# First attention of a four-layer transformer: another order of ScalarE's work, and two tiles in other PSUM banks

## The diff under test

ScalarE's step is reordered. Before: `take_sum`, copy of `oT` (pair three back), copy of `pT`, once per item the modulation and the cut of `hT`, rounding of q, rounding of k, copy of `v`, both exponential pairs. After: copy of `pT`, modulation, rounding of q, exponentials of head 0, rounding of k, exponentials of head 1, copy of `oT` (now of the pair two back), copy of `v`, cut of `hT`, `take_sum`. The projection of `v` goes to the second half of the bank of `o` (`v_ps`) instead of a bank of q and k, is issued ahead of q and k, has a semaphore of its own, and waits for the copies of `v` and `oT`. The row transposes go to the last 128 columns of the two banks of `pT` (`ht_ps`), one step earlier. On VectorE, `normalise` and `row_stats` move behind the rests of q and k. `take_sum`, the residual and `row_stats` come one step earlier in the pipeline.

```diff
--- before.py
+++ after.py
@@ -434,12 +434,13 @@
         rec = sb("rec", [P, 2, 2, NT])
         qk_ps = k.banks[0:2]
         s_ps, pT_ps = k.banks[2:4], k.banks[4:6]
-        o_ps, y_ps = k.banks[6], k.banks[7]
+        o_ps, v_ps, y_ps = k.banks[6][:, 0:T], k.banks[6][:, T:2 * T], k.banks[7]
+        ht_ps = k.psum.rearrange("p (b c) -> p b c", b=8)[:, 4:6, C:512]
         names = ("chain", "var", "std", "rstd", "xn", "ht_mm", "ht", "ht_rounded", "ht_cut", "W_rounded", "W_cut",
-                 "qk_mm", "qk_rounded", "qk", "v", "s_mm",
+                 "qk_mm", "qk_rounded", "qk", "v_mm", "v", "s_mm",
                  "nmax", "masked", "exp", "den", "rec", "p", "pT_mm", "pT0", "pT1", "o_mm", "oT", "y_mm", "taken", "biased", "weighted", "added")
         s = signals(nc, ctx, "a0_", names)
-        LAST, LEAD, LAG = PER - 1, 6, 5
+        LAST, LEAD, LAG = PER - 1, 6, 4
 
         def halves(x, i, first, end):
             return [x[:, i, part, first:end] for part in range(2)]
@@ -460,8 +461,8 @@
                 pool.wait_ge(k.gate_in[phase], 16 * GATE_PIECES)
 
                 def step(at):
-                    if at.p == 3 and at.shift(-4).real:
-                        biased_residual_by_pool(pool, n, at.shift(-4), k.gate[phase % 2],
+                    if at.p == 2 and at.shift(-3).real:
+                        biased_residual_by_pool(pool, n, at.shift(-3), k.gate[phase % 2],
                                                 w["bo0"].unsqueeze(1).to_broadcast([P, NT, P]), s["taken"], s["biased"],
                                                 s["weighted"], s["added"])
                     ni = at.shift(3)
@@ -480,6 +481,10 @@
 
                 def step(at):
                     nx, b1, b2, b3 = at.shift(1), at.shift(-1), at.shift(-2), at.shift(-3)
+                    def rounded(nx, i):
+                        wait(act, s["qk_mm"], nx, 2, 1 - i)
+                        act.copy(qk[:, nx.ring(2), i, 0, :], qk_ps[i][:, 0:T]).then_inc(s["qk_rounded"], 1)
+
                     def exps(h):
                         r = at.ring(2)
                         wait(act, s["nmax"], at, 2, 1 - h)
@@ -490,33 +495,37 @@
                         act.activation(p[:, at.ring(4), h, P:C], s_ps[h][:, T:2 * T], ACT.Exp,
                                        bias=nmax[:, r, h, 1:2], accum_out=sums[:, r, h, 1:2]).then_inc(s["exp"], 1)
 
-                    if at.p == 3 and at.shift(-4).real:
-                        take_sum(act, n, at.shift(-4), y_ps, s["y_mm"], s["biased"], s["taken"])
-                    if b3.real:
-                        wait(act, s["o_mm"], b3)
-                        wait(act, s["y_mm"], b3.shift(-2))
-                        act.copy(oT[:, b3.ring(2), :], o_ps[:, 0:T]).then_inc(s["oT"], 1)
                     if b2.real:
                         wait(act, s["pT_mm"], b2, 2)
                         wait(act, s["o_mm"], b2.shift(-2))
                         act.copy(pT[:, b2.ring(2), 1, :], pT_ps[1][:, 0:C]).then_inc(s["pT1"], 1)
-                    if at.p == 5:
-                        ni = at.shift(3)
-                        if ni.real:
-                            wait(act, s["ht_mm"], ni, item=True)
-                            modulated(act, k, phase, ni, qk_ps[0][:, T:2 * T], n.hT[:, ni.s // PER % 2, :], s["ht"])
-                            cut_hT(act, n, ni, s["ht"], s["ht_rounded"])
+                    ni = at.shift(4)
+                    if at.p == 4 and ni.real:
+                        wait(act, s["ht_mm"], ni, item=True)
+                        wait(act, s["pT0"], b2)
+                        modulated(act, k, phase, ni, ht_ps, n.hT[:, ni.s // PER % 2, :].rearrange("p (t q) -> p t q", t=NT),
+                                  s["ht"])
                     if nx.real:
                         wait(act, s["s_mm"], nx.shift(-2))
-                        for i in range(2):
-                            wait(act, s["qk_mm"], nx, 2, 1 - i)
-                            act.copy(qk[:, nx.ring(2), i, 0, :], qk_ps[i][:, 0:T]).then_inc(s["qk_rounded"], 1)
-                        wait(act, s["o_mm"], nx.shift(-7 - nx.p % 2))
-                        act.copy(v[:, nx.s // 2 % 4, nx.p % 2, :], qk_ps[1][:, T:2 * T]).then_inc(s["v"], 1)
+                        rounded(nx, 0)
                     if at.real:
                         exps(0)
+                    if nx.real:
+                        rounded(nx, 1)
                     if at.real:
                         exps(1)
+                    if b2.real:
+                        wait(act, s["o_mm"], b2)
+                        wait(act, s["y_mm"], b2.shift(-2))
+                        act.copy(oT[:, b2.ring(2), :], o_ps).then_inc(s["oT"], 1)
+                    if nx.real:
+                        wait(act, s["v_mm"], nx)
+                        wait(act, s["o_mm"], nx.shift(-7 - nx.p % 2))
+                        act.copy(v[:, nx.s // 2 % 4, nx.p % 2, :], v_ps).then_inc(s["v"], 1)
+                    if at.p == 4 and ni.real:
+                        cut_hT(act, n, ni, s["ht"], s["ht_rounded"])
+                    if at.p == 2 and b3.real:
+                        take_sum(act, n, b3, y_ps, s["y_mm"], s["biased"], s["taken"])
 
                 walk(act, PER, 2, LEAD, LAG, step)
 
@@ -527,12 +536,15 @@
 
                 def step(at):
                     nx, b1, b2, b3 = at.shift(1), at.shift(-1), at.shift(-2), at.shift(-3)
-                    ni = at.shift(3)
-                    if at.p == 5 and ni.real:
+                    if at.p == 5:
+                        wait(pe, s["ht"], at.shift(3), item=True)
+                    ni = at.shift(4)
+                    if at.p == 4 and ni.real:
                         wait(pe, s["xn"], ni, item=True)
-                        wait(pe, s["qk"], at, 2, 1)
-                        for t in range(NT):
-                            mm = pe.transpose(qk_ps[0][:, T + t * P:T + (t + 1) * P], n.xn[:, t, :], k.ident[:])
+                        wait(pe, s["pT0"], b2.shift(-1))
+                        wait(pe, s["pT1"], b2.shift(-1))
+                        for t in range(NT):
+                            mm = pe.transpose(ht_ps[:, t, :], n.xn[:, t, :], k.ident[:])
                         mm.then_inc(s["ht_mm"], 1)
                     if b2.real:
                         wait(pe, s["p"], b2)
@@ -556,14 +568,13 @@
                         item = nx.s // PER % 2
                         if nx.p == 0:
                             wait(pe, s["ht_cut"], nx, item=True)
-                        if at.p == 5:
-                            wait(pe, s["ht"], at.shift(3), item=True)
                         t, first = nx.p % 2, nx.p // 2 * 2 * P
+                        wait(pe, s["v"], nx.shift(-1))
+                        wait(pe, s["oT"], b3)
+                        matmul3(pe, v_ps, halves(n.hT2, item, t * P, (t + 1) * P),
+                                [W[:, 2, part, first:first + 2 * P] for part in range(2)]).then_inc(s["v_mm"], 1)
                         for i in range(2):
                             wait(pe, s["qk"], nx.shift(-1), 2, 1 - i)
-                            if i:
-                                matmul3(pe, qk_ps[1][:, T:2 * T], halves(n.hT2, item, t * P, (t + 1) * P),
-                                        [W[:, 2, part, first:first + 2 * P] for part in range(2)])
                             matmul3(pe, qk_ps[i][:, 0:T], [W[:, i, part, nx.p * P:(nx.p + 1) * P] for part in range(2)],
                                     halves(n.hT2, item, 0, T)).then_inc(s["qk_mm"], 1)
                     def mask(h):
@@ -615,8 +626,6 @@
 
                 def step(at):
                     nx, b1, b2, b3 = at.shift(1), at.shift(-1), at.shift(-2), at.shift(-3)
-                    if at.p == 2 and at.shift(6).real:
-                        normalise(dve, n, at.shift(6), s["ht_mm"], s["xn"])
                     if b2.real:
                         wait(dve, s["pT_mm"], b2, 2, 1)
                         wait(dve, s["o_mm"], b2.shift(-2))
@@ -628,8 +637,6 @@
                             dve.tensor_reduce(nmax[:, at.ring(2), h, :],
                                               s_ps[h][:].rearrange("p (t k) -> p t k", t=NT), AX_X, ALU.max,
                                               negate=True).then_inc(s["nmax"], 1)
-                    if at.p == 4 and at.shift(-5).real:
-                        row_stats(dve, n, at.shift(-5), s["added"])
                     if b1.real:
                         r = b1.ring(2)
                         wait(dve, s["exp"], b1, 2)
@@ -644,12 +651,14 @@
                         i.then_inc(s["p"], 1)
                     if nx.real:
                         for i in range(2):
-                            if i == 0:
-                                wait(dve, s["qk_rounded"], nx, 2, 1)
-                            else:
-                                wait(dve, s["v"], nx)
+                            wait(dve, s["qk_rounded"], nx, 2, 1 - i)
```

(5 more changed lines are left out.)

## The computation

```python
HEADS, DIM_HEAD, EPS = 16, 64, 1e-08
h = _layernorm(x, axis=-1) * (1 + ca) + sa          # x: 16 x 256 x 128
q = (h @ Wq).reshape(B, N, H, Dh).transpose(0, 2, 1, 3)
kv = h @ Wkv                                        # k and v likewise
s = jnp.einsum('bhid,bhjd->bhij', q * Dh ** -0.5, k)
gm = jnp.max(s, axis=-1, keepdims=True)
p = jnp.where(causal_mask, 0.0, jnp.exp(s - gm))
out = jnp.einsum('bhij,bhjd->bhid', p, v) / (jnp.sum(p, axis=-1, keepdims=True) + EPS)
x = x + ga * (out.transpose(0, 2, 1, 3).reshape(B, N, H * Dh) @ Wo + bo)
```

## Baseline

| | |
|---|---|
| measured, median of 3 runs | 2815.62 us (2811.14 to 2815.95) |
| profiled execution, its own time | 2808.51 us |
| its span in the trace | 2806.8 us |
| PE busy | 2535.8 us (90%) |
| DVE busy | 1971.7 us (70%) |
| ACT busy | 1416.5 us (50%) |
| POOL busy | 660.1 us (24%) |

### Profiler output for the unedited kernel

One profiled execution on the slowest core, in us unless ns is written; L12 is line 12 of the kernel. 1 busy time (PEld: TensorE's weight loads), 2 busy tenths in 40 slices (PEclk: granted clock), 3 DMA queues, 4 the chain that ended last, 5 costly groups with the idle time before them and its releaser, 6 DMA issues. The chain is left out here.

```text
span 2806.8 us, 65268 instructions
## 1 busy us (share of the span) xinstructions
PE 2535.8 (90%) x20904; PEld 2129.8 (76%) x20904; DVE 1971.7 (70%) x6148; ACT 1416.5 (50%) x4025; POOL 660.1 (24%) x1195
## 2 busy tenths in 40 slices
PE   4999999997999989999996999968997886999888
PEld 3777777776888879999996999956665464666566
DVE  4878878786777568888885777756775225777687
ACT  3777777775555445565654322314554132555544
POOL 0000000000111100001100111146774025777322
PEclk9999999998999999999998999979998897999899
DMA  5000000002000245555554000037553754655100
GB/s 147 2 2 0 1 1 1 1 1 62 4 0 0 59 142 169 165 170 170 168 167 108 2 0 0 0 116 191 151 152 89 84 55 109 168 147 150 37 14 17
DMA packets 196168, 212.10 MB, mean 76 GB/s; under 512 B 12628, under 2 KB 179940, under 8 KB 194676
## 3 DMA queue, kind: packets, MB, share of 16 engines
q1 hardware_dynamic: 195956, 209.64, 28.2%
HBM read 108.95 MB, written 90.65 MB: 71 GB/s over the span
## 5 line engine op out<-in xcount | busy, mean ns | idle before, releaser
L628 DVE TENSOR_REDUCE a_nmax<-bank 128x2 f32<-128x512 f32 x256 | 164.9, 686 | 98.9 <-PE bank L549 98.9
L1098 ACT ACTIVATE a_p<-a_p,a_nmax 128x256 f32<-128x256 f32 x256 | 128.3, 502 | 209.1 <-DVE a_nmax L1286 205.3
L221 POOL TENSOR_TENSOR delta<-y,arena 128x256 f32<-128x256 f32 x32 | 24.7, 772 | 787.9 <-ACT y L214 787.9
L1734 ACT ACTIVATE a_p<-bank 128x1024 f32<-128x1024 f32 (+1 forms) x256 | 193.4, 808 | 23.7 <-PE bank L1789 19.1
L1362 ACT ACTIVATE f_silu<-bank 128x512 f32<-128x512 f32 x128 | 76.5, 597 | 214.5 <-PE bank L125 214.5
L820 ACT ACTIVATE f_hidden<-bank,arena 128x256 f32<-128x256 f32 x256 | 120.3, 472 | 114.8 <-PE bank L125 113.5
L513 ACT CAST a_qk<-bank 128x256 fp32r<-128x256 f32 x256 | 95.0, 374 | 163.3 <-PE bank L125 163.3
L883 PE MATMUL bank<-arena,f_hidden 128*128 128x128 f32 x1024 | 171.6, 288 | 6.4 <-DVE f_acc L937 5.2
L139 POOL TENSOR_TENSOR hT<-hT 128x256 fp32r<-128x256 f32 x64 | 47.0, 734 | 523.5 <-ACT hT L132 481.9
L1677 POOL TENSOR_SCALAR_AFFINE_SELECT a_p<-a_p 128x512 f32<-128x512 f32 x256 | 162.9, 636 | 0.0
L937 DVE SCALAR_TENSOR_TENSOR f_acc<-bank,f_cw,f_acc 128x128 f32<-128x128 f32 x448 | 134.8, 345 | 38.8 <-PE bank L883 36.1
(11 more groups left out here) (321 smaller groups left out, 8210.9 us busy)
## 6 DMA issues: line engine op xcount, KB each, us to landing
pos_dram<-a_pos SPq DMA_DIRECT2D x128, 383.0 KB, 2.8
a_stack<-rows_dram SPq DMA_DIRECT2D x128, 320.0 KB, 4.1
rows_dram<-a_cut SPq DMA_DIRECT2D x192, 192.0 KB, 2.4
a_shifted<-pos_dram SPq DMA_DIRECT2D x128, 256.0 KB, 2.7
f_merged<-f_staged SPq DMA_DIRECT2D x16, 578.0 KB, 9.0
gate<-gates_dram SPq DMA_DIRECT2D x32, 256.0 KB, 11.0
arena<-in_task SPq DMA_DIRECT2D x4, 1156.0 KB, 7.8
x<-in_x SPq DMA_DIRECT2D x4, 512.0 KB, 8.3
```

Of the source, the lines that this page charges most:

```text
L628: dve.tensor_reduce(nmax[:, at.ring(2), h, :], s_ps[h][:].rearrange("p (t k) -> p t k", t=NT), AX_X, ALU.max, negate=True).then_inc(s["nma ...
L1734: act.activation(p[:, b4.ring(2), first:end], sT_ps[:, first:end], ACT.Exp).then_inc(s["exp"], 1)
```

## Expected

The prediction took a loop of three engines, closed by ScalarE's exponentials, to bound the kernel at 4.67 us a head pair. 18 us from plain steps plus 16 us per-item work, 34 us, less 6 us, gave 2788 us, between 2770 and 2808.

## On the chip

Faster: a run takes 0.91% less time than it did.

The changed kernel takes 2787.69 us (median of 4 runs, 2785.45 to 2793.91) where the kernel before took 2814.76 us: a ratio of 0.9909, with a 95% interval of 0.989 to 0.9929, 27 us. The profiled execution took 2785.45 us, its span is 2783.7 us, 23.1 us under that of before.

A forecast was written before the change was run, and what follows sets the result against it.

The forecast's parts named there:

- ScalarE, not VectorE, closes the loop: Before the scores: ScalarE's last exponential releases them, ending 0.11 us before the weight load, though the row names VectorE.
- The gain of a plain step: Each plain step of the first attention: 0.14 us less, to a period of 4.53 us, 18 us in 128 steps.
- the start of the first exponential: On ScalarE after the first mask: at about 403.43 instead of 403.84, 0.41 us earlier.
- k's rounding: On ScalarE between the two exponential pairs: takes back one pitch, 0.27 us, of the earlier start.
- The work once per item: Four steps per item: row transposes and row statistics, 1.23 us, move into slack; 1.0 us times 16, 16 us gained.
- The 0.25 us that the prediction kept: Once per item on a full TensorE: about 0.25 us still charged for the row transposes.
- The allowance of 6 us: Taken off the 34 us sum for waits not seen, above all v's projection waiting on its copy.
- the rival: Shared bank: v's projection waits 0.3 us a step, loop grows 0.16 us, 20 us, about 2836 us; slower given 0.08.

## Looking back

### Why the prediction was right, and where its sum was not

The main cause: in a step of the first attention the last exponential of ScalarE releases the next scores, and the change took the copy of v (0.26 us) out of the way to it and the row transposes out of their wait for the rests of q and k. The stage became 16 us shorter between two marks in the traces. The forecast was 2788 us, between 2770 and 2808 us, and 2787.69 us was measured. That the two agree so closely is luck: the prediction added up 34 us in the stage and took 6 us off, the stage gave 16 us, and 6.8 us of the 23.1 us by which the spans of the two traces differ lay in code that the change does not touch.

**ScalarE, not VectorE, closes the loop: right.** The prediction read that off the ends (ScalarE 0.11 us before the scores, VectorE 0.34 us), against the name in the row. With only the first exponential pair moved ahead of k and v, the kernel before became 21.6 us slower, 4.86 us a step, and the scores started 0.11 us behind ScalarE and 0.47 us behind VectorE. In the plain steps of all eight traces the scores start 0.11 to 0.12 us behind ScalarE (medians), while their distance to VectorE moves between 0.20 and 0.47 us. The page "Perfetto Trace Analysis" of the Trainium skill says, in the section on the per-instruction lifecycle, that the window shown for ScalarE and VectorE leaves out decoding and the propagation of semaphores. A steady gap of 0.11 us in which the profile shows nothing fits that.

**The gain of a plain step: right in kind, too large in size.** It was to be 0.14 us and 18 us in all; it was 0.10 us, from 4.68 to 4.58, or 12.7 us over 127 intervals. The step that failed is the start of the first exponential, put 0.03 us behind the mask's end; it starts 0.09 us behind. Most of the rest was as forecast: k's rounding came between the two pairs and took back 0.26 us.

**What gave it is the copy of v, not the exponentials going first.** The prediction began with the first exponential, which no longer stands behind the rounding of k and the copy of v. Moved ahead of k and v with both still between the pairs, it costs 0.18 us a step: the second pair, whose end releases the scores, starts 1.41 us behind the mask's end instead of 1.24. With v gone from there, as in the changed kernel, it starts 1.15 us behind, and the step falls from 4.86 to 4.58 us. And with k's rounding put back ahead of both pairs in the changed kernel, it starts 1.11 us behind, the step is 4.53 us and the stage 5.9 us shorter. There the second mask, queued on TensorE behind the product with v, is the last to end before the second pair. So the gain is that the copy of v left the way to the second pair, and a part of it was lost again by letting the first pair pass k. No run moved the copy of v alone in the kernel before.

**The work once per item: right in its greater part, somewhat too large.** The prediction put 1.23 us an item on the row transposes and the row statistics, let both move into slack, kept 0.25 us for the transposes on a full TensorE, and so came to 1.0 us an item, 16 us. The surplus of the two steps over plain ones fell from 1.18 to 0.40 us, 0.8 us an item or about 12 us. With the transposes alone put back behind the rests of q and k, their step took 5.42 instead of 4.58 us and the stage was 9.9 us longer, so their wait is most of it. Moving the statistics gained next to nothing: in the last item, where nothing is transposed, the surplus of the two steps was 0.28 us before and is 0.25 us after. The 0.25 us that the prediction kept came out in number only. With the loop written out a surplus of 0.24 us is left, but it is there too in the last item, where nothing is transposed. It stands where GpSimd's addition overlaps VectorE's scaling of the probabilities, which takes 1.33 us instead of 1.01 there, and TensorE waits for it. The transposes by themselves, in the first item, where no sum is added yet, made their step 0.10 us longer. That the overlap slows the scaling is read off the traces, and no run moved GpSimd's work alone.

**The jumps back: missed.** The loop of the first attention takes two items a lap, with five jumps back. The prediction left them out. Before, each of the five laid 0.8 us on its two steps, most of it hidden in the engines' idle time; after, 2.1 us, so that about 7 us of the gain were given back there. VectorE then stands still for 2.5 to 2.7 us instead of 1.8 to 1.9, and ScalarE twice instead of once. Written out, without a jump, the loop gives 5.8 us in the kernel before and 14.3 us in the changed one: of a gain of 24.4 us the loop took back 8.5. The page "Runtime: NRT & Kernel Launch" of the Trainium skill, in its section on instruction fetch, says: "Branching breaks sequential prefetch", with the fetch of the target's page before work goes on, and that instructions come in blocks of 16 KiB. The gaps of 1.5 to 2.7 us at the jumps, gone with the loop written out, agree with it. That the second gap on ScalarE is the end of such a block just behind the jump's target would fit, but was not tried: it is argued, not shown.

**The allowance of 6 us, and the rival.** The 6 us were for waits not seen, and the rival was that the projection of v, in the bank that it now shares with `o`, would wait 0.3 us in every step for the late copies of oT and v. It did not wait in a plain step (v's copy ended at 400.93, while TensorE was loading weights for the scores until 401.31), so the shared bank cost nothing there. What the sum had too much, 18 us, lay in the plain steps (5 us), the work once per item (4 us), the jumps (7 us) and small surpluses in the loop (about 2 us).

**The whole time.** 27 us were measured first, and 20.7 us (ratio 0.9924, 0.991 to 0.9939) when the same kernel was timed again; the stage's 16 us are steady within 0.2 us between two traces. The rest is in unchanged code, which took from 2116.8 to 2130.7 us in eight traces. A kernel's median can't carry a claim of a few microseconds here; the time between two marks in the stage can.

### What to carry to other kernels

Read the releaser off the ends: in a wait for several semaphores, list when each engine named in the waits ended, and see which end stands the usual 0.1 us before the start, even if the row names another. Then ask for each instruction ahead of the closing one whether it must be there; moving the closing work forward gains nothing if it is split around what was ahead of it. When a loop is tightened, look at the steps where it jumps back as well: they cost more once the slack that hid them is gone or their code stands elsewhere.

### What the runs showed of the hardware beyond this

A jump back stopped VectorE for 1.8 to 1.9 us in the kernel before and 2.5 to 2.9 us in two traces of the changed one, with the same copy as the first instruction behind it; on ScalarE it was one stop of 1.8 to 2.0 us against two of 1.5 to 2.0 us. With ScalarE's first exponential pair alone moved ahead in the kernel before, VectorE's stops rose to 2.7 to 2.9 us, though none of VectorE's instructions had changed; ScalarE had one stop of 1.6 to 1.7 us, and the step took 6.3 to 6.5 us instead of 5.0 to 5.1. With k's rounding ahead of both pairs in the changed kernel it was the other way: VectorE stopped for 1.7 to 2.0 us, ScalarE twice, and the step took 6.7 to 7.0 us. Why the price differs between programs that do the same work stays open.

One scaling of 128x128 on VectorE took 0.32 us (mean of 497); in the 15 steps of the changed kernel in which GpSimd's addition over 128x256 ran beside one of them, that one took 0.70 us.
